# A graph network's self loops: from the gathered list to an addition where the chunk's sum is closed

### What is the reference?

```python
# x (12500, 128), src and dst (212500,)
h = jnp.maximum(_layernorm(x), 0.0)
row, col = src, dst
def step(h, _):                                       # five times
    messages = h[col] @ W_msg.T + b_msg
    agg = segment_sum(messages, row, num_segments=12500)
    gi, gh = agg @ W_ih.T + b_ih, h @ W_hh.T + b_hh   # each split in r, z, n
    r, z = sigmoid(i_r + h_r), sigmoid(i_z + h_z)
    n = tanh(i_n + r * h_n)
    return (1.0 - z) * n + z * h, None
out = x + h_after_five_steps
```

### What does the change do?

Listed edges whose two ends are the same node are sent to where the surplus of the list goes, beyond the tiles. An edge counts as one if its ends are equal and the next edge of the sorted list has another destination; for this the list's follower on the next partition is fetched too (`next_dst`), and a sum checks that as many edges are left as there should be. The ranges shrink: an A chunk has 26 tiles instead of 30, the B chunk 11 instead of 13, so their sets are 7 and 3 instead of 8 and 4. For A and B chunks the closing moves from ScalarE to VectorE, where `close_with_self` scales the sum and adds the chunk's own state in one instruction, ahead of the one-hots of the last set of the next chunk; their degrees get 1 added. C chunks are closed as before. The counting of ring uses follows the new sets.

```diff
     NA, NB, NC = NCH - 1 - C1, 1, C1
 
 
-    RANGES = {"A": [(0, 7), (6, 15), (13, 22), (20, 29)], "B": [(0, 7), (6, 12)], "C": [(0, 6), (5, 13), (11, 19), (17, 25)]}
+    RANGES = {"A": [(0, 6), (5, 13), (11, 19), (17, 25)], "B": [(0, 6), (5, 10)], "C": [(0, 6), (5, 13), (11, 19), (17, 25)]}
     TILES = {cls: r[-1][1] + 1 for cls, r in RANGES.items()}
     TA, TB, TC = TILES["A"], TILES["B"], TILES["C"]
     FIELD = 4096
...
     SET = 4
     SETS = {cls: -(-n // SET) for cls, n in TILES.items()}
     RING = 8
-    assert SETS == {"A": 8, "B": 4, "C": 7} and NA % 2 == 1 and NC % 2 == 1
+    assert SETS == {"A": 7, "B": 3, "C": 7} and NA % 2 == 1 and NC % 2 == 1
 
     NT = -(-N // P)
     TD = NT - T1
...
         def is_ahead(cls, s, k):
             return cls == "C" and s == 0 and (not isinstance(k, int) or k < AHEAD)
 
+        def b_before(cls, s, k):
+
+            return s + (1 if cls == "C" and not is_ahead(cls, s, k) else 0)
+
         def uses(cls, s, k, i):
 
-            if cls == "A":
-                return s * 25 + k + ahead(cls, s, k) if i < 4 else (s * 24 + k + ahead(cls, s, k) if i < 7 else s * 9 + k)
-            if cls == "B":
-                return s * 25 + 9 + ahead(cls, s, k)
-            if is_ahead(cls, s, k):
-                return k
-            return s * 25 + k + 10 if i < 4 else s * 24 + k + 9
+            if i < SETS["B"]:
+                return number(cls, s, k)
+            return number(cls, s, k) - b_before(cls, s, k)
 
         def rows_before(cls, s, k, i):
 
-            if i == 3:
-                if is_ahead(cls, s, k):
-                    return k * 4
-                return s * 97 + {"A": k * 4 + 4 * ahead("A", s, k), "B": 36 + 4 * ahead("B", s, k), "C": k * 4 + 37}[cls]
+            if i == 2:
+                return uses(cls, s, k, i) * SET - b_before(cls, s, k)
             if i == 6:
-                if is_ahead(cls, s, k):
-                    return k * 2
-                return s * 66 + {"A": k * 4 + 2 * ahead("A", s, k), "C": k * 2 + 36}[cls]
-            if i == 7:
-                return s * 18 + k * 2
+                return uses(cls, s, k, i) * 2
             return uses(cls, s, k, i) * SET
 
         def size(cls, i):
             return min(SET, TILES[cls] - i * SET)
 
-        assert [size("A", 7), size("B", 3), size("C", 6)] == [2, 1, 2]
+        assert [size("A", 6), size("B", 2), size("C", 6)] == [2, 3, 2]
 
         def windows(cls, g):
             return [j for j, (a, b) in enumerate(RANGES[cls]) if a <= g <= b]
...
             pool.wait_ge(dve_search, 2)
             nc.gpsimd.indirect_dma_start(d2d, None, dst1, bass.IndirectOffsetOnAxis(ap=smalli[:, 2:3], axis=0)).then_inc(list_loaded, 16)
             nc.gpsimd.indirect_dma_start(d2s, None, src1, bass.IndirectOffsetOnAxis(ap=smalli[:, 2:3], axis=0)).then_inc(list_loaded, 16)
+            pool.wait_ge(next_ready, 1)
+            nc.gpsimd.indirect_dma_start(next_dst[:], None, dst1, bass.IndirectOffsetOnAxis(ap=smalli[:, 3:4], axis=0)).then_inc(list_loaded, 16)
             pool.wait_ge(dve_search, 3)
             nc.gpsimd.indirect_dma_start(dwin, None, dst1, bass.IndirectOffsetOnAxis(ap=smalli[:, 1:2], axis=0)).then_inc(dwin_loaded, 16)
             pool.wait_ge(dve_search, 4)
...
                         act.dma_start(rows[i], blocks[i * B32:(i + 1) * B32, :].rearrange("p (a j c) -> p a j c", a=2, c=B32)
                                       ).then_inc(rows_stored, 16)
 
-                def close(q, c, s, buf):
-
-                    act.wait_ge(dense_done, q * UNITS + UNITS)
-                    nc.scalar.mul(S_sb, sumT[buf], 1.0 / (SCALE * HOT)).then_inc(s_ready, 1)
+                def close(q, cls, c, s, buf):
+
+                    if cls == "C":
+                        act.wait_ge(dense_done, q * UNITS + UNITS)
+                        nc.scalar.mul(S_sb, sumT[buf], 1.0 / (SCALE * HOT)).then_inc(s_ready, 1)
                     if s == 0:
                         act.wait_ge(deg_summed_up, q + 1)
                         act.sem_inc(act_turns, 1)
...
             link(nc.vector.tensor_tensor(small[:, 9:10], small[:, 7:8], small[:, 8:9], ALU.subtract))
             link(nc.vector.tensor_copy(smalli[:, 2:3], small[:, 8:9]))
             dve.sem_inc(dve_search, 1)
+            link(nc.vector.tensor_scalar(small[:, 13:14], small[:, 8:9], float(K2), None, ALU.add))
+            link(nc.vector.tensor_scalar(small[:, 14:15], small[:, 13:14], float(E - 1), None, ALU.min))
+            link(nc.vector.tensor_tensor(small[:, 15:16], small[:, 13:14], small[:, 14:15], ALU.subtract))
+            link(nc.vector.tensor_copy(smalli[:, 3:4], small[:, 14:15]))
+            dve.sem_inc(next_ready, 1)
 
             link(nc.vector.tensor_tensor(diff_f, dfull[:, 0:K], dfull[:, 1:K + 1], ALU.subtract))
             link(nc.vector.tensor_reduce(bad[:, 0:1], diff_f, AX_X, ALU.max))
...
             b_f, b_q, b_a = (work[:, v * K2:(v + 1) * K2].bitcast(F32) for v in range(3))
             link(nc.vector.tensor_copy(jf, jj))
             link(nc.vector.tensor_scalar(jf, jf, small[:, 9:10], 99.0, ALU.is_lt, ALU.mult))
+            dve.wait_ge(list_loaded, 48)
+            link(nc.vector.tensor_copy(small[:, 13:14], next_dst[:]))
+            link(nc.vector.tensor_tensor(small[:, 13:14], small[:, 13:14], small[:, 15:16], ALU.add))
+            link(nc.vector.tensor_tensor(b_f, d2s, d2d, ALU.is_equal))
+            nc.vector.tensor_tensor(b_q[:, 0:K2 - 1], d2d[:, 0:K2 - 1], d2d[:, 1:K2], ALU.not_equal)
+            link(nc.vector.tensor_scalar(b_q[:, K2 - 1:K2], d2d[:, K2 - 1:K2], small[:, 13:14], None, ALU.not_equal))
+            link(nc.vector.tensor_tensor(b_f, b_f, b_q, ALU.mult))
+            link(nc.vector.scalar_tensor_tensor(out=jf, in0=b_f, scalar=99.0, in1=jf, op0=ALU.mult, op1=ALU.max))
             link(nc.vector.tensor_scalar(past, jf, 0.0, None, ALU.is_gt))
-            dve.wait_ge(list_loaded, 32)
             positions(d2s, b_f, b_q, b_a, d2s)
             tmp_i = b_q.bitcast(I32)
             link(nc.vector.tensor_scalar(tmp_i, d2s, HALF.bit_length() - 1, None, ALU.logical_shift_right))
...
             dve.wait_ge(prefix_ready, 1)
             link(nc.vector.tensor_copy(total[:], ps_m[:, 0:NWIN]))
             link(nc.vector.tensor_tensor_scan(cum[:], total[:], total[:], 0.0, ALU.add, ALU.max))
+            link(nc.vector.scalar_tensor_tensor(out=small[:, 14:15], in0=cum[:, NWIN - 1:NWIN], scalar=-float(E - T2), in1=small[:, 6:7],
+                                                op0=ALU.add, op1=ALU.add))
+            nc.vector.tensor_tensor(bad[:, 8:9], small[:, 14:15], small[:, 14:15], ALU.mult)
             link(nc.vector.tensor_tensor(begin[:], cum[:], total[:], ALU.subtract))
             first_of = by_chunk(begin[:])[:, :, 0:1].to_broadcast([P, NCH, 4])
             link(nc.vector.tensor_tensor(by_chunk(cum[:]), by_chunk(cum[:]), first_of, ALU.subtract))
...
                     nc.vector.tensor_tensor(out_rows[buf], out_rows[buf], out_turn[buf].rearrange("p (t k) -> p t k", k=P),
                                             ALU.add).then_inc(out_added, 1)
 
-                def add_degrees(q):
+                def add_degrees(q, cls):
                     dve.wait_ge(deg2_done, q + 1)
                     dve.wait_ge(deg_loaded, q * 16 + 16)
                     dve.sem_inc(dve_turns, 1)
-                    nc.vector.tensor_tensor(deg[:], ps_in, deg[:], ALU.add).then_inc(deg_summed_up, 1)
+                    if cls == "C":
+                        nc.vector.tensor_tensor(deg[:], ps_in, deg[:], ALU.add).then_inc(deg_summed_up, 1)
+                    else:
+                        nc.vector.scalar_tensor_tensor(out=deg[:], in0=ps_in, scalar=1.0, in1=deg[:], op0=ALU.add, op1=ALU.add
+                                                       ).then_inc(deg_summed_up, 1)
+
+                def close_with_self(q, c, buf):
+
+                    dve.wait_ge(dense_done, q * UNITS + UNITS)
+                    nc.vector.scalar_tensor_tensor(out=S_sb, in0=sumT[buf], scalar=1.0 / (SCALE * HOT), in1=hT[:, bass.ds(c * CHUNK, CHUNK)],
+                                                   op0=ALU.mult, op1=ALU.add).then_inc(s_ready, 1)
 
                 def body(cls, s, k, buf):
                     n = number(cls, s, k)
                     col = {"A": k * TA, "B": COL_B, "C": k * TC + COL_C}[cls]
                     for g in range(TILES[cls]):
                         i = g // SET
+                        if g == (SETS[cls] - 1) * SET and not opens(cls, s, k) and class_before(cls, s, k) != "C":
+                            close_with_self(n - 1, chunk_before(cls, s, k)[0], 1 - buf)
                         if g % SET == 0:
                             dve.wait_ge(set_done[i], uses(cls, s, k, i) + 1)
                         w = WIN * len(windows(cls, g))
...
                     if not opens(cls, s, k):
                         c, its_step = chunk_before(cls, s, k)
                         if its_step == 0:
```

(22 more changed lines are left out.)

### What does the profiler show before the change?

The page is one execution under the profiler, slowest core; times in us unless marked ns, Lnnn a source line. Parts: engine busy times, 40 slices in busy tenths (PEclk is TensorE's granted clock), DMA queues, the critical chain, the costliest instruction groups (busy, mean ns, idle before and its releaser), DMA issues. The chain is left out here.

```text
span 5337.5 us, 84221 instructions
## 1 busy us (share of the span) xinstructions
PE 5129.6 (96%) x26869; PEld 2553.6 (48%) x26870; DVE 2730.2 (51%) x7178; ACT 1196.2 (22%) x1825; POOL 3915.1 (73%) x4057
## 2 busy tenths in 40 slices
PE   5399999899999999999999999999999999999998
PEld 1234444455555554555555555555555555555554
DVE  8899999655665633333333433333343333333332
ACT  7499999200000000000000000000000000000000
POOL 3777777677777777777777777777777777777774
PEclk8699999999999999999999999999999999999999
DMA  5155555666666766666676666666666667666654
GB/s 169 31 143 145 142 142 144 180 177 180 181 177 183 195 198 172 191 181 178 176 206 180 190 181 184 174 188 199 176 192 179 185 178 208 183 194 183 189 178 124
DMA packets 1042825, 928.33 MB, mean 174 GB/s; under 512 B 510914, under 2 KB 774462, under 8 KB 1042525
## 3 DMA queue, kind: packets, MB, share of 16 engines
q1 hardware_dynamic: 482406, 662.31, 40.2%
q0 software_dynamic: 129888, 224.86, 16.0%
q10 hardware_dynamic: 430358, 39.09, 5.9%
HBM read 778.74 MB, written 147.17 MB: 173 GB/s over the span
## 5 line engine op out<-in xcount | busy, mean ns | idle before, releaser
L666 POOL DMA_INDIRECT f_ring<-fast_hrows,f_work x3365 | 3240.6, 963 | 1085.9 <-issue 1026.6
L938 PE MATMUL f_ps_a<-f_ring,f_hr 128*128 128x512 fp8e4 (+1 forms) x15000 | 3358.2, 375 | 8.9 <-DMA f_ring<-fast_adj 8.9
L938 PEld LDWEIGHTS f_ps_a<-f_ring,f_hr 128*128 128x128 f16 x15000 | 1444.2, 98 | 1608.3 <-issue 149.8
L1417 DVE TENSOR_SCALAR f_ring<-f_iota_h,f_work 128x128 f16<-128x128 f16 (+1 forms) x3365 | 646.8, 282 | 1076.9 <-PE f_ps_a L950 1064.9
L647 POOL DMA_INDIRECT fast_rec<-f_slots x656 | 641.0, 977 | 214.9 <-issue 199.7
L769 ACT ACTIVATE f_work<-f_ps_a 128x512 f32<-128x512 f32 x125 | 74.6, 597 | 2686.3 <-PE f_ps_a L938 2509.6
L1357 DVE SCALAR_TENSOR_TENSOR f_work<-f_deg,f_bias_c,f_ps_c 128x512 f32<-128x512 f32 x125 | 93.5, 748 | 1114.1 <-PE f_ps_deg L977 1114.1
L950 PE MATMUL f_ps_a<-f_ring 128*128 128x128 f16 (+1 forms) x6730 | 627.6, 235 | 18.5 <-DMA f_ring<-fast_hrows,f_work 18.3
L950 PEld LDWEIGHTS f_ps_a<-f_ring 128*128 128x128 f16 x6730 | 511.8, 98 | 248.3 <-issue 17.8
L1307 DVE TENSOR_SCALAR f_ring<-f_ps_m,f_work 128x256 uint16<-128x256 f16 x1536 | 504.9, 397 | 0.0
L897 PE MATMUL f_ps_deg<-f_ring,f_sel 128*128 128x512 fp8e4 x1536 | 456.7, 379 | 0.0
(11 more groups left out here) (305 smaller groups left out, 2920.2 us busy)
## 6 DMA issues: line engine op xcount, KB each, us to landing
f_ring<-fast_adj SPq DMA_DIRECT2D x750, 640.0 KB
fast_adj<-f_ring SPq DMA_DIRECT2D x192, 512.0 KB
f_ring<-fast_hrows,f_work POOLq DMA_INDIRECT x3365
f_deg<-fast_deg SPq DMA_DIRECT2D x125, 256.0 KB
fast_hrows<-f_work ACTq DMA_DIRECT2D x400, 64.0 KB
f_hr<-fast_hrows SPq DMA_DIRECT2D x24, 640.0 KB, 7.4
fast_rec<-f_slots POOLq DMA_INDIRECT x656
fast_hrows<-f_deg SPq DMA_DIRECT2D x1, 6528.0 KB, 39.0
```

The source lines that it names most:

```text
L666: nc.gpsimd.indirect_dma_start(G[:, g * 2 * H:(g + 1) * 2 * H], None, hrows, bass.IndirectOffsetOnAxis(ap=idx_tab[:, col + g:col + g + 1], ...
L938: mm = pe.matmul(sumT[buf][:, 0:cols], lhsT=hr[:, t, a * H:(a + 1) * H], rhs=a_f8[:, t * CHUNK:t * CHUNK + cols], start=(t == 0 and a == 0 ...
L1417: ins = nc.vector.tensor_scalar(OH[:, g * HALF:g * HALF + w], iota_h[:, 0:w], loc[:, bass.ds(col + g, 1)], HOT, ALU.is_equal, ALU.mult)
```

### How fast was the old version?

| | before |
|---|---|
| median of 3 runs | 5337.72 us (5336.21 to 5338.05) |
| span of the profiled execution | 5337.5 us |
| PE busy | 5129.6 us (96%), 26869 instructions |
| DVE busy | 2730.2 us (51%), 7178 |
| ACT busy | 1196.2 us (22%), 1825 |
| POOL busy | 3915.1 us (73%), 4057 |
| gathers (L666, POOL) | 3365, busy 3240.6 us, 963 ns each; idle before them 1085.9 us, of which 1026.6 "issue" |
| gathered matmuls (L950, PE) | 6730, busy 627.6 us; idle before them 18.5 us, of which 18.3 until a gather's DMA |

### What was predicted before the run?

TensorE was taken to bound the kernel where the change acts, almost never idle in the five steps. 5337.7 us less 20.9 for matmuls and 9.4 for waits, plus 4.3 for setup, gave about 5312 us, range 5304 to 5321.

### Did it help?

The kernel now needs 0.65% less time.

The changed kernel takes 5303.6 us (median of 4 runs, 5302.77 to 5305.53), the kernel before, run beside it, 5337.89: a ratio of 0.9935, 95% interval [0.9922, 0.9947], 34.3 us less. That is faster as forecast, by a third more than the 26 us of the sum, and just outside the range (5304 to 5321). The profiled execution took 5303.27 us with a span of 5301.4, 36.1 less than the span before.

The account below looks back on a forecast made before the run.

Parts of the forecast that it names:

- the 26 us of the sum: Whole kernel: 20.9 us of matmuls and 9.4 of waits saved, 4.3 of setup added, 5337.7 to about 5312 us.
- The direction: Whole kernel: faster, chance 0.94; within 0.2%, 0.04; slower, 0.02.
- the size of the waits: TensorE waiting for gathers in step 1's nine A chunks: about 9 us back there, almost nothing in the other steps.
- The narrow matmuls: TensorE in the five steps: 380 matmuls of 128 columns removed, 55 ns each, worth 20.9 us.
- The setup: Before the steps: four VectorE passes at about 0.84 us and some tiny ones add about 4.3 us, all exposed.
- The closing on VectorE: Closing of a sum, moved from ScalarE: about 0.75 us, hidden behind 16 dense matmuls of 3.5 us.
- The way to a slower kernel that the forecast named: VectorE closes late in 50 gathered chunks, stalling TensorE over 0.6 us each, over 30 us together: 5342 us; slower, chance 0.02.

### Why was the prediction right in kind and too small?

**The direction held, the size did not.** Some terms for what follows. The kernel sums edges in chunks of 512 receiving nodes; each of its five steps has nine A chunks, one short B chunk and fifteen C chunks. For a chunk GpSimd fetches rows of states by gathers, one per tile, and TensorE multiplies each tile's rows; the change takes an A chunk from 30 tiles to 26 and the B chunk from 13 to 11. GpSimd's lead is the time from the end of a chunk's last gather's issue to the start of the matmuls on it. Forecast were 20.9 us for 380 narrow matmuls less on TensorE, 9.4 us for waits that end, and 4.3 us for a longer setup, 26 us in sum; the time fell from 5337.9 to 5303.6 us, by 34.3, and the span of the profiled execution by 36.1. Of these 36.1, 35.5 lie in the A chunks, 3.3 in the B chunks and 1.0 behind the last update, and the setup took 3.5 away.

**The step that failed is the size of the waits.** The forecast compared the 327.0 us that the nine A chunks of step 1 took with nine times a C chunk's 34.85 us plus 0.44 each for eight more matmuls, found 9.4 us of waiting, and expected almost none in the other steps. But the ninth distance ends inside the short B chunk, whose dense tiles are half as wide: without waits it measures 32.60 us after the change, not 34.86. This baseline was 2.3 us too long in each of steps 1 to 4 and 1.3 in step 0, and hid that much waiting. In the kernel with four gathers per A chunk and two per B chunk left out and every matmul kept, the A chunks took 18.0 us less than before: that is what the waits were worth, 11.9 us in step 1 and 0.7 to 2.3 in each other step, 6.2 together, where the forecast had almost nothing. Some 1.7 of the 11.9, an estimate from 12 dense matmuls that took 4.27 us where 13 others had taken 2.80, is TensorE's clock, which fell to 0.50 behind one of the waits.

**The main cause of the gain, shown by runs, is GpSimd's pace in the A chunks, and the saved matmuls count only once it is out of the way.** GpSimd started a gather every 1.25 us, and with 30 of them it took 37.75 us from one A chunk's first gather to the next one's (1939.83 to 1977.59), while TensorE needed 35.25 us for the chunk. So every A chunk used up 2.5 us of GpSimd's lead, until TensorE waited for each chunk's last gathers to land. With 26 and 11 gathers in place of 30 and 13 and all matmuls kept, the kernel fell from 5339.9 to 5319.9 us. With the matmuls removed but four surplus gathers issued behind each A chunk and two behind each B chunk it took 5334.1, only 5.8 less than before, and step 1's A chunks were as long as ever (326.9 us). Where the gathers do not hold it up, each A chunk is 0.39 us shorter without its eight matmuls, 17.6 us for 45 of them. With eight iota instructions behind each A chunk and four behind each B chunk, GpSimd time without transfers, the changed kernel took 5316.7 us instead of 5303.6 (beside a kernel before that was 2 us slower), and its A chunks lost 10.0 us in step 1, where the lead is shortest, and 0.1 or less in each other step. So the engine's time is enough to bring the waits back.

In the Trainium skill, the page Perfetto Trace Analysis, section What "DMA-bound" means, names among the ways to be DMA-bound the issuing engine's own track, solid with DMA slices, and says that such a slice is descriptor generation and not data movement. The trace agrees with the second, since matmuls could start only some 3.5 us after the last issue ended; solid the track was not, with 0.94 us busy of each 1.25.

**The narrow matmuls were a little cheaper than forecast.** From the starts of two groups they were put at 55 ns each; an undisturbed A chunk lost 0.39 us with eight of them, 49 ns each. The term was 17.6 us for the A chunks instead of 19.8. The B chunks gave 3.3 us: about 1.0 for their 20 matmuls, an estimate at 49 ns each, and of the 1.9 in the last step (26.50 to 24.61 us) all but some 0.2 is no saved work. There TensorE waits 2.09 us for VectorE in both kernels, and before the change its granted clock was 0.52 in the next 2.44 us, after it 1.00. The forecast had no such term, and with one profile of each kernel this part of the gain may be luck.

**The setup was sized well.** Four passes of 0.84 us and some tiny ones were to cost 4.3 us, all exposed; the first update came 3.5 us later (1018.07 to 1021.54): the added passes take 4.0 us, from 32.84 to 36.85 in the trace, but the load ahead of them ended 0.3 us sooner, and the run's first chunk waited 2.0 us for its gathers instead of 4.5.

**The closing on VectorE stayed hidden,** as forecast: it takes 0.69 us, no wait of TensorE for it shows, and with all sums closed on ScalarE again the span is the same, 5301.4 us. The way to a slower kernel that the forecast named, a late closing in each of 50 chunks, did not come about.

### What carries over to other kernels?

Follow two engines that feed each other by the lead of the one over the other, chunk by chunk: a producer that is slower in one class of work costs nothing until its lead has run out, and then its whole deficit. Here the lead began at some 23 us in four steps and at 13 in one, 2.5 us went in each A chunk, and the waits were 0.7 to 2.3 us in each of the four and 11.9 in the other. Work taken off such a chunk must come off both engines, or the one left behind takes the gain. And when a wait is found by subtracting an undisturbed chunk, the stretch must end in the same kind of chunk as the baseline.

### What was unexpected of the hardware?

GpSimd was 73% busy over the span and yet the limit in the A chunks, since 0.30 us of each 1.25 us between gathers counts as "issue" and not as busy. The Trainium skill, Perfetto Trace Analysis, section Identifying the Most-Contended Engine, takes busy share as a fair measure for GpSimd; here the distance of the starts was the better one. TensorE's idle column told 18.3 us of waits for gathers, 4.5 of them in the run's first chunk, where the A chunks alone had lost 18.0 us: 13.9 of the 18.0 were shown as idle, and the rest lay in matmuls that were counted as busy, some 1.7 of it (the estimate above) in those that ran at the clock of 0.50. The share of TensorE's busy time was 96% before and after.
